# Audio tower on one core: score banks released one at a time, value products after the wide ones, combined weights in four products, and a new order on every engine

## The edit

`exp_s` does one bank at a time and signals each, six signals a quad for three. In `front_sv` the four wide products come first and the twelve value products behind them. The weights made of weights come from four products of 112 columns, where sixteen were, over one tile `mw`; what they need is loaded ahead of the other small weights and counted on its own semaphore, and the scaling of `gam` becomes a step of its own. The orders of all engines and the banks are new; the step begins at another place of the same cycle, so most indices go up by one.

```diff
+            first(whl[:, :, 0:NFEAT], hl_w.rearrange("n d h -> d n h"))
...
+            first(wk_s[:, :, :], wk.rearrange("n o d -> o n d"))
+            for n in range(NH):
+                first(mw[:, n, 64:80], wv[n].rearrange("o d -> d o"))
...
             def make_w(bank):
-                pe.wait_ge(ff_loaded, FF_LOADS)
+                pe.wait_ge(w_loaded, W_LOADS)
...
-                    w = whl2[:, n, :, :].rearrange("o a f -> o (a f)")
-                    pe.matmul(psum[:, bank, 64 * n:64 * n + 64], w, m_s[:, n, :, :].rearrange("p e d -> p (e d)"), start=True, stop=True)
...
+                    mm = pe.matmul(psum[:, bank, 112 * n:112 * n + 112], whl2[:, n, :, :].rearrange("o a f -> o (a f)"), mw[:, n, :],
+                                   start=True, stop=True)
...
-                    for k in range(NJ):
+                for k in range(NJ):
+                    for n in range(NH):
                         mm = pe.matmul(psum[QB * n:QB * n + QB, bank + 1, NFEAT * k:NFEAT * k + NFEAT], x3T[64:128, n, QB * k:QB * k + QB],
...
-            def exp_s(j, bank, done):
-                for par in range(2):
-                    for hp in range(HP):
-                        ins = act.activation(pu[:, j, par, hp, 0:NTOK], psum[:, bank + par, NTOK * hp:NTOK * hp + NTOK], ACT.Exp,
-                                             bias=mx[:, j, par, hp:hp + 1], scale=-1.0, accum_out=pl[:, j, par, hp:hp + 1])
+            def exp_s(j, par, bank, done):
+                for hp in range(HP):
+                    ins = act.activation(pu[:, j, par, hp, 0:NTOK], psum[:, bank + par, NTOK * hp:NTOK * hp + NTOK], ACT.Exp,
+                                         bias=mx[:, j, par, hp:hp + 1], scale=-1.0, accum_out=pl[:, j, par, hp:hp + 1])
                 ins.then_inc(done, 1)
```

More of the change, by code:

```diff
@@ L21 @@
 MASKED = -1.0e30
-FF_LOADS = 16 * (6 * NH + 38)
+FF_LOADS = 16 * (5 * NH + 34)
+W_LOADS = 16 * (NH + 4)
 def positive(v):
@@ L389, in quad @@
                     load(g + 6)
[L390 to L397, removed]
+                if exists(g - 12, TAIL):
+                    sp.wait_ge(ho_made, 3 * g - 33)
+                    store(g - 12, (g - 12) % 2)
+                if TAIL <= g - 12 < NQUAD:
+                    sp.wait_ge(ho_made_late, 3 * g - 120)
+                    store(g - 12, (g - 12) % 2)
+            for g in range(44):
                 quad(g)
@@ L555, in quad @@
                     weigh(g)
[L556 to L579, removed]
+            for g in range(0, 44):
                 quad(g)
@@ new lines, in quad @@
+                if exists(g - 2, NQUAD):
+                    if g - 2 >= 10:
+                        pe.wait_ge(fo_copied, g - 11)
+                    if 3 <= g - 2 < 10:
+                        pe.wait_ge(at_added, g - 4)
+                    turn(g - 2, 1, 1, x_turned)
+                if exists(g - 2, NQUAD):
+                    if g - 2 < 5:
+                        pe.wait_ge(x_copied, 2 * g - 3)
+                    if g - 2 >= 5:
+                        pe.wait_ge(p_exped, 6 * g - 37)
+                    turn(g - 2, 2, 0, x_turned)
@@ new lines, in quad @@
+                if exists(g - 12, NQUAD):
+                    if g - 12 < 23:
+                        pe.wait_ge(at_xT, g - 2)
+                    if 23 <= g - 12 < 27:
+                        pe.wait_ge(p_exped, 6 * g - 36)
+                    if g - 12 >= 28:
+                        pe.wait_ge(fo_copied, g - 11)
+                    head_logits(7)
+                if g - 5 == 0:
+                    pe.wait_ge(w_read, 1)
+                    make_w2(2)
+                if g - 6 == 0:
+                    pe.wait_ge(x_copied, 2 * g - 2)
+                    front_resid(1)
@@ new lines, in quad @@
+                if exists(g - 7, NQUAD):
+                    if g - 7 < 2:
+                        pe.wait_ge(x_copied, 2 * g - 2)
+                    if g - 7 >= 2:
+                        pe.wait_ge(r1_fxc, g - 8)
+                    if g - 7 < 31:
+                        pe.wait_ge(s_shifted2, 2 * g - 10)
+                    mix3(g - 7, 1)
+                if exists(g - 6, NQUAD):
+                    if g - 6 == 0:
+                        pe.wait_ge(s_shifted2, 2 * g - 10)
+                    turn_p3(0, 5, p_turned)
@@ new lines, in quad @@
+                if exists(g - 9, NQUAD):
+                    if g - 9 >= 3:
+                        pe.wait_ge(fl_shifted, 2 * g - 22)
+                    if g - 9 >= 30:
+                        pe.wait_ge(r1_fxc, g - 8)
+                    layer1(7)
+                if exists(g - 7, NQUAD):
+                    pe.wait_ge(c_guarded, 3 * g - 20)
+                    if g - 7 < 29:
+                        pe.wait_ge(at_exped, 6 * g - 18)
+                    turn_c(0, 6, c_turned)
+                if exists(g - 7, NQUAD):
+                    if g - 7 >= 2:
+                        pe.wait_ge(r1_hx, g - 8)
+                    pe.wait_ge(c_guarded, 3 * g - 19)
+                    turn_c(2, 7, c_turned)
@@ new lines, in quad @@
+                if exists(g - 6, NQUAD):
+                    if g - 6 == 0:
+                        pe.wait_ge(f_resid, 1)
+                    if g - 6 >= 1:
+                        pe.wait_ge(c_guarded, 3 * g - 18)
+                    score3_b(g - 6, 1)
+                if exists(g - 6, NQUAD):
+                    if g - 6 < 28:
+                        pe.wait_ge(x_copied2, g - 1)
+                    turn_p3(1, 0, p_turned)
+                if exists(g - 6, NQUAD):
+                    pe.wait_ge(p_exped, 6 * g - 35)
+                    turn_p3(2, 5, p_turned)
@@ new lines, in quad @@
+                if exists(g - 5, NQUAD):
+                    if g - 5 == 0:
+                        pe.wait_ge(ln3_done, g - 4)
+                    front_turn(7)
+                if exists(g - 7, NQUAD):
+                    if g - 7 == 31:
+                        pe.wait_ge(c_copied, 3 * g - 20)
+                    if g - 7 == 31:
+                        pe.wait_ge(c_guarded, 3 * g - 18)
+                    turn_c(1, 6, c_turned)
+                if exists(g - 2, NQUAD):
+                    if g - 2 >= 4:
+                        pe.wait_ge(p_exped, 6 * g - 34)
+                    if g - 2 < 4:
+                        pe.wait_ge(x_copied2, g - 1)
+                    if g - 2 < 4:
+                        pe.wait_ge(x_copied, 2 * g - 2)
+                    if g - 2 < 4:
+                        pe.wait_ge(picks_weighted, g - 1)
+                    pool_x(g - 2, 0)
@@ new lines, in quad @@
+                if exists(g - 6, NQUAD):
+                    if g - 6 < 31:
+                        pe.wait_ge(f_xT, g - 4)
+                    pe.wait_ge(s_shifted0, 2 * g - 10)
+                    turn_p3(5, 7, p_turned)
+                if exists(g - 3, NQUAD):
+                    if g - 3 >= 4:
+                        pe.wait_ge(c_copied, 3 * g - 18)
+                    if g - 3 == 3:
+                        pe.wait_ge(p_exped, 6 * g - 33)
+                    if 1 <= g - 3 < 4:
+                        pe.wait_ge(at_exped, 6 * g - 18)
+                    if g - 3 == 0:
+                        pe.wait_ge(at_xT, g - 2)
+                    project(g - 3, 1, 5, at_proj)
@@ new lines, in quad @@
+                if exists(g - 5, NQUAD):
+                    if g - 5 < 30:
+                        pe.wait_ge(at_kp, 2 * g - 5)
+                    if g - 5 >= 30:
+                        pe.wait_ge(p_exped, 6 * g - 33)
+                    front_sv(4)
+                if exists(g - 3, NQUAD):
+                    pe.wait_ge(at_kp, 2 * g - 4)
+                    score(g - 3, 0, 6, at_scored)
+                if exists(g - 5, NQUAD):
+                    front_pair(2, 2, f_k)
+                if exists(g - 3, NQUAD):
+                    if g - 3 >= 2:
+                        pe.wait_ge(f_sxT, g - 4)
+                    score(g - 3, 1, 4, at_scored)
@@ new lines, in quad @@
+                if exists(g - 4, NQUAD):
+                    if g - 4 >= 1:
+                        pe.wait_ge(f_kp, 2 * g - 8)
+                    pe.wait_ge(at_pturned, 3 * g - 9)
+                    mix(g - 4, 0)
+                if exists(g - 9, NQUAD):
+                    if g - 9 < 26:
+                        pe.wait_ge(at_exped, 6 * g - 17)
+                    if 26 <= g - 9 < 30:
+                        pe.wait_ge(c_copied, 3 * g - 18)
+                    if g - 9 >= 28:
+                        pe.wait_ge(h_masked, g - 8)
+                    layer2(6)
@@ L819, in quad @@
+                if exists(g - 1, NQUAD) and (g - 1) % 2 == 0:
+                    pe.wait_ge(tok_normed, (g - 1) // 2 + 1)
+                    if g - 1 >= 4:
+                        pe.wait_ge(at_cT, 2 * g - 7)
+                    tok_turn(3)
+                if exists(g, NQUAD) and (g) % 2 == 0:
+                    if g >= 4:
+                        pe.wait_ge(at_exped, 6 * g - 16)
```

(172 more changed lines are left out.)

590 lines of the change are left out of this document (199 added, 391 removed).

## The computation

```python
# x: (128, 64, 750) -> h: (128, 94, 64)
xp = pad(x, 752).reshape(128, 64, 94, 8).transpose(0, 2, 3, 1)
h = sum(xp * softmax(xp @ tok_w + tok_b, axis=2), axis=2)      # pooled tokens
n = layernorm(h)                                              # attention: 8 heads, rank 32
s = (n @ Q_h.T) @ (n @ K_h.T).T / sqrt(64)
h = h + sum_h(softmax(s) @ n @ VO_h)
sx = layernorm(h) @ hl_w.T + hl_b                             # 4 heads of 16
s = (sx @ wq[n, e].T) @ (sx @ wk[n].T).T * 4 + causal         # 4 experts e
out = where(sx == 0, 0, softmax(s) @ (sx @ wv.T))
mixed = sum_e(out * softmax(out @ gate_w + gate_b))
f = layernorm16(mixed + resid)
f2 = layernorm16(where(f == 0, 0, relu(f @ fc1 + b1) @ fc2 + b2) + f)
h = h + f2 * softmax(f2 @ fgate_w.T)
```

## The kernel as it stood

| what | value |
|---|---|
| median of 3 runs | 998.52 us (990.73 to 998.78) |
| the profiled execution | 996.14 us, span 994.4 us |
| TensorE busy | 847.6 us, 85% |
| VectorE busy | 756.6 us, 76% |
| ScalarE busy | 737.6 us, 74% |
| GpSimd busy | 694.4 us, 70% |

### One profiled run, no edit

The page is one execution under the profiler, slowest core; times in us unless marked ns, Lnnn a source line. Parts: engine busy times, 40 slices in busy tenths (PEclk is TensorE's granted clock), DMA queues, the critical chain, the costliest instruction groups (busy, mean ns, idle before and its releaser), DMA issues.

```text
span 994.4 us, 50395 instructions
## 1 busy us (share of the span) xinstructions
PE 847.6 (85%) x22080; PEld 588.5 (59%) x22080; DVE 756.6 (76%) x1786; ACT 737.6 (74%) x2631; POOL 694.4 (70%) x1084
## 2 busy tenths in 40 slices
PE   5688889898899989998998988998999988887852
PEld 4366656665666656666666656665666665555631
DVE  3456677877788887888888887787888887776765
ACT  2676778888777888888877878888878888774531
POOL 4443346576688777787788777787878778766594
PEclk8798999999999999999999999999999999999985
DMA  6310111110011111110111111101000000000001
GB/s 198 96 36 34 35 34 35 35 34 9 29 34 35 38 38 38 38 37 4 39 38 38 38 38 38 37 20 30 7 8 7 8 5 6 7 7 7 11 8 22
DMA packets 34701, 31.27 MB, mean 31 GB/s; under 512 B 26289, under 2 KB 26289, under 8 KB 34481
## 3 DMA queue, kind: packets, MB, share of 16 engines
q1 hardware_dynamic: 33926, 28.00, 9.3%
q10 hardware_dynamic: 554, 0.05, 0.0%
HBM read 24.95 MB, written 3.08 MB: 28 GB/s over the span
## 4 chain that ended last, share of the span: by engine, by line
PE 57%; ACT 21%; DVE 16%; issue 3%; POOL 2%; DMA 1%; POOLq 0%; SPq 0%; DVEq 0%
ACT pu L1083 13%; PE psum L775 7%; DVE pu L1381 6%; DVE mx L1379 6%; PE psum L784 6%; PE psum L765 6%; PE psum L658 5%; PE psum L709 4%; PE psum L758 4%; PE psum L742 3%; PE psum L666 3%; ACT cT L1088 3%; PE psum L607 3%; ACT kp L1110 3%; PE psum L599 2%
## 5 line engine op out<-in xcount | busy, mean ns | idle before, releaser
L1083 ACT ACTIVATE pu<-psum,mx 128x94 f32<-128x94 f32 x768 | 254.4, 425 | 4.0 <-DVE mx L1354 4.0
L1083 ACT ACTIVATION_READ_ACCUMULATOR pu<-psum,mx 128x1 f32 x768 | 215.5, 293 | 0.0
L460 POOL TENSOR_TENSOR pu<-pu,pr 128x752 f32<-128x752 f32 x96 | 139.0, 1448 | 37.3 <-DVE pr L1357 37.3
L493 POOL TENSOR_TENSOR st<-st,neg_half 128x12 f32<-128x12 f32 x64 | 145.5, 2274 | 5.0
L1379 DVE TENSOR_REDUCE mx<-psum 128x16 f32<-128x1536 f32 (+2 forms) x96 | 117.0, 1219 | 28.0 <-PE psum L742 19.3
L1354 DVE TENSOR_REDUCE mx<-psum 128x8 f32<-128x752 f32 x96 | 90.0, 939 | 60.3 <-PE psum L666 59.8
L1121 ACT ACTIVATE pT<-psum 128x512 f32<-128x512 f32 x192 | 115.1, 616 | 20.6 <-PE psum L765 19.9
L666 PE MATMUL psum<-kp,xT 64*32 64x376 f32 x1536 | 105.6, 485 | 19.4 <-DVE ft L1451 11.6
L1381 DVE TENSOR_TENSOR pu<-psum,mx 128x1536 f32<-128x1536 f32 (+2 forms) x96 | 117.6, 1225 | 3.3
L765 PE MATMUL psum<-ident_w,pu 128*128 128x128 f32 x768 | 115.0, 280 | 1.5 <-DVE pu L1381 1.3
L1360 DVE STREAM_TRANSPOSE pT<-pu 128x768 f32<-128x768 f32 x96 | 91.9, 961 | 3.8
(11 more groups left out here) (182 smaller groups left out, 2087.8 us busy)
## 6 DMA issues: line engine op xcount, KB each, us to landing
xs<-in_x SPq DMA_DIRECT2D x64, 375.0 KB, 3.6
out_h<-ho SPq DMA_DIRECT2D x126, 16.0 KB, 1.7
out_h<-ho SPq DMA_DIRECT2D x126, 7.5 KB, 1.8
gx<-in_L_ffn_gate_w SPq DMA_DIRECT2D x16, 0.2 KB
fc<-in_L_ffn_fc_w SPq DMA_DIRECT2D x12, 1.0 KB
fc<-in_L_ffn_fc_b SPq DMA_DIRECT2D x12, 0.1 KB
vo_w<-in_L_attn_VO SPq DMA_DIRECT2D x2, 64.0 KB, 6.6
q_w<-in_L_attn_Q SPq DMA_DIRECT2D x1, 64.0 KB, 7.2
```

Of the source, the lines that this page charges most:

```text
L460: pool.tensor_tensor(p, p, bcast(pr[:, j, :, :].rearrange("p a b -> p (a b)"), 2, NTOK), ALU.mult).then_inc(done, 1)
L493: pool.tensor_tensor(st[:, k, 3, :], st[:, k, 2, :], neg_half[:, 0:NJ * NH], ALU.pow).then_inc(rstd, 1)
L1083: ins = act.activation(pu[:, j, par, hp, 0:NTOK], psum[:, bank + par, NTOK * hp:NTOK * hp + NTOK], ACT.Exp, bias=mx[:, j, par, hp:hp + 1], ...
```

## Timing with the edit

The kernel now needs 3.6% less time.

The kernel takes 961.95 us (median of 4 runs, 960.05 to 964.85) against 998.65 us for the kernel before on the same chip: a ratio of 0.9639, 95% interval 0.9565 to 0.9714, or 36.7 us. The profiled execution after has a span of 963.1 us.

The account below looks back on a forecast made before the run. TensorE was taken to bound the kernel, about 91% busy in the middle. Half of 37.7 us of waits, value products and combined weights gave 19 + 3 + 2 = 24 us, to 975 us, range 952 to 1000.

Parts of the forecast that it names:

- the engine and the direction: Middle of the kernel: TensorE bounds it, busy 249.11 of 275 us; chance 0.66 of faster by over 1%.
- the three waits: TensorE's reachable waits around attention output and second feed-forward product: together 37.7 us, about half expected to reappear, 19 us gained.
- the third tile's scores: Scores of the third query tile: waits of 11.6 us for the mask and 5.7 us for exponentials, reachable by moving them back.
- second feed-forward product: Waits 9.7 us in 26 quads for both attention banks; will need only the first, released about 1.29 us earlier.
- the output's second half: Behind the transposed attention output: 10.7 us waiting for the copy of oT, to be covered by scores and a turn of x.
- its guess of one half: Over the 37.7 us of reachable waits: about half reappears at other waits, since VectorE and ScalarE keep their work; 19 us remain.
- The other side: Later third-tile scores delay minimum, exponentials and softmax: a new 1.2 us wait in 32 quads, 38 us, 1012 us; slower chance 0.14.
- The value products behind the wide ones: Stretch of about 1.0 us ahead of the scores: large products first may give 0.1 us a quad, some 3 us.
- The combined weights: At the start of the kernel, acting once: counted as 2 us gained.
- the feed-forward mixing: Still waits for the third tile's reduction and subtraction, 21.4 us, with about as much work before it as now.

Follow-up runs that it names:

- that stretch alone: Kernel before, with only the order and banks from attention mixing to second half of attention output as in the changed kernel, layer2 waiting for one bank: 1018.88 us, ratio 1.0236.

## Review

### Why the time came out inside the range, and which step was wrong

**The main cause.** A new order of the engines, together with one thing that it needs: four of the eight exponentials of attention tile 2 moved on ScalarE from in front of the copies that TensorE waits for to behind them. With all eight together again, and TensorE's transposes of the softmax going on after the first four as in the changed kernel, it took 988.2 us instead of 962.0; with tile 2 given back whole 991.6 us; with every score tile given back whole 995.1 us, no measurable gain over the kernel before (ratio 0.9977, 0.9943 to 1.0011). The 27 quads from the third attention mixing to the thirtieth took 754.1 us before, 730.2 in the changed kernel, and 748.9, 754.5 and 754.9 in these three. The saving shows in another place, between the mixing product of the feed-forward softmax and the next attention mixing: 14.88 us a quad, where it was 15.73. The deferred half keeps the loop ahead of it (second half of the attention output, addition, maximum, subtraction, feed-forward mixing) at 5.45 us while the order changes. With tile 2 whole that loop takes 6.10 us, and 0.65 us times 32 quads, 21 us, is most of what is lost. Most of the rest of the gain is at the start: the third mixing began 10.0 us earlier in the profiled executions.

**Right: the engine and the direction.** TensorE bounds the middle and does nearly the same work with fewer gaps: 94% busy between 225 and 500 us (258.74 of 275) for 91%. The time fell by 36.7 us, where 24 were forecast.

**Right as to the rows, but worth nothing alone: the three waits.** The waits of the third tile's scores, of the second feed-forward product and of the output's second half were to go, 37.7 us, and half of it to come back elsewhere. In the changed kernel the first two are gone and 1.4 us of the third are left, and waits of 8.8 and 8.8 us for the copies of `cT` stand there, of which 3.7 us were there before. But with that stretch alone put into the kernel before, these waits went too and the kernel took 1018.9 us, 2.4% longer: a turn of x then waited 0.54 us a quad for the third tile's exponentials and a transpose 0.53 us for the addition. So the sum came near by its guess of one half, and not because its terms were the gain.

**The step that failed: the halves were sized as one earlier bank.** The exponentials of a tile now give back their two banks one at a time. These halves were counted only where the second feed-forward product "will now need only the first bank", 9.7 us, with the words that "both other busy engines keep their work". That use of the halves is small: with tile 2 whole and it undone too, the stretch from the attention mixing to the second half of the output grew from 6.86 to 7.31 us in steps with token scores, and the kernels took 991.6 and 995.1 us, with intervals that overlap. The large use was passed over, though the list for ScalarE showed it: the halves let one half of a tile's exponentials wait for a better place in that engine's order. Undoing it cost 24 to 26 us with the transposes going on early and 28 to 30 us without.

**The other side was real.** The strongest danger named was that the third tile's scores, moved back, take their exponentials and the softmax behind them along, 1012 us. The kernel before with that stretch alone, at 1018.9 us, showed the part with the exponentials: a turn of x waited for them in every quad. The change escapes it by the deferred half.

**Value products and weights.** The value products behind the wide ones were put at 3 us, from a stretch of about 1.0 us ahead of the scores; by their starts the scores came 0.64 us behind the first wide product before and after, and it is the mixing behind them that came 0.13 us sooner. With the value products between the wide ones again the changed kernel took 969.4 us, 7 to 10 us more by the medians and 4.6 us more in the profiled executions, where the quads account for about 4. The combined weights were put at 2 us at the start: their products took 1.14 us for 3.75, and a wait of 1.5 us ahead of them went, about 4 us together, but the weights were not tried alone. The rest of the 10.0 us at the start was not in the forecast: TensorE's granted clock averaged 0.97 between 50 and 100 us, where it was 0.90, and no run shows how much that is worth. The end was left out too: behind the thirtieth mixing it became 2.7 us longer; three waits of 4.0 to 4.8 us for `fx` on VectorE lie there, and no run took them apart.

**As forecast: the feed-forward mixing.** It waited 21.4 us for the subtraction before and 20.6 us after.

**What stays open.** The deferred half was not tried in the order of the kernel before, where the loop to the feed-forward mixing took 5.45 us with all eight exponentials together. So the runs show that the new order doesn't pay without it, and not what it is worth alone. Of the 0.85 us a quad behind the feed-forward mixing, 0.27 are the transposes of `fx` that moved ahead of it and about 0.45 the fewer gaps put down to issue (12.0 us in 19.5 quads before, 3.3 in 20.2 after). That the gaps themselves are worth that much was not shown: the one run that lowered them by order alone, to 5.7 us, made its pieces 1.0 us a quad longer, and that kernel took 1011.8 us.

### What to carry to other kernels

Look at what stands in front of each copy that the bounding engine waits for: work split in two lets half of it wait until nothing is held up behind it, and here, within the new order, this was worth about 25 us, where the earlier bank was worth at most a few. A list of waits says who came last, not what a wait is worth: take it out and measure which wait ends just behind it. For a loop over several engines, cut the period at a few pieces and compare the parts; that showed where the time went, and the list of waits didn't.

The Trainium skill, "PSUM — Partial Sum Buffer", section "PSUM bank collisions raise a hardware error", says that two engines may not touch one bank in the same group of 32 partitions at once, and that semaphores have to keep them apart by bank and such group of partitions, or more simply by bank alone. No run here shows a collision; what the trace of the kernel with all eight exponentials together shows is the price of keeping apart: a turn of x waits up to 0.96 us for ScalarE's copy of `foT`, whose bank it uses.

### What the runs showed of the hardware that I had not expected

The gaps of TensorE put down to "issue" go with instruction fetches. In all 18 such gaps between 225 and 775 us of the kernel before, an instruction packet of 16 KB ended 1.2 to 1.5 us ahead of the gap's end and the next began 1.0 to 1.3 us behind it; such packets follow each other by 3.3 us at the closest. The trace has 173 of them for 44,160 products and weight loads, about 255 to a packet. From `mix3` to the end of `pool_x` (the pooling of the tokens) the kernel before issues 318 products and as many weight loads in 7.6 us, which is 2.5 packets, or 8.2 us at that distance: an estimate. Large pieces spread among them went with fewer gaps.

Breaking up a row of small products isn't free. With two large pieces moved into it, that row and the pieces moved or standing next to it took 1.0 us more a quad, though TensorE's products show no new wait for another engine in front of them.
